# LayerNorm, linear-attention projections and FiLM block: x also loaded transposed, the norm applied behind the k and q products

### What does this kernel compute?

```python
xn = _layernorm(x, norm_scale, norm_bias)        # over the 512 features
q = xn @ Wq + bq;  k = xn @ Wk + bk;  v = xn @ Wv + bv
k = jnp.where(mask, -jnp.inf, k); v = jnp.where(mask, 0.0, v)
q = softmax over the 32 features of a head (16 heads); k = softmax over the 2048 tokens
attn = einsum('bhse,bhsd->bhed', k, v);  y = einsum('bhtd,bhed->bhte', q, attn)
scale, shift = split(silu(emb) @ film_emb_W + film_emb_b)
h = _layernorm(y, film_norm_scale, film_norm_bias) * (1 + scale) + shift
return x + silu(h) @ film_out_W + film_out_b
```

### Which lines change?

The host-side wrapper lays out x a second time, as 128 features by 128 tokens for each chunk of each tile, and it is loaded beside x. TensorE multiplies the raw transposed x. The mean is taken out of the weights instead: for each of Wk and Wq, four matmuls with a matrix of norm_scale/512 in every column give the mean over features in PSUM, and VectorE subtracts it from the scaled weights before they are split. For Wv the same is done later by one matmul. rstd multiplies k and q as VectorE takes them from PSUM, in the instruction that adds the bias row. ScalarE makes z as x times rstd. The low part of the transposed x moves from VectorE to GpSimd, the key mask moves into the instruction of the running maximum and into the bias of the exponential, and the first batch's small work is spread anew over the tiles. The transposes of z are gone; those of the q softmax stay. The six small vectors come as one array, laid out in columns. At the start six small matmuls run on a tile of ones.

```diff
+            def load_xT(b, i, u):
+                sp.dma_start(xT_raw[u].rearrange("p c t -> p (c t)"), xT[b, i]).then_inc(xT_in[u], 16)
...
+            load_w("k", wk)
             load_x(0, 0, 0)
+            load_w("q", wq)
+            load_xT(0, 1, 1)
             load_x(0, 1, 1)
-            load_w("k", wk)
             sp.dma_start(bkq_b["k"], bk.partition_broadcast(P)).then_inc(bkq_in, 16)
+            sp.dma_start(bkq_b["q"], bq.partition_broadcast(P)).then_inc(bkq_in, 16)
             sp.dma_start(mask_i[:, :, :], mask.rearrange("b (p i) -> p b i", i=TILES)).then_inc(mask_in, 16)
-            load_w("q", wq)
-            sp.dma_start(bkq_b["q"], bq.partition_broadcast(P)).then_inc(bkq_in, 16)
             for b in range(B):
                 n0 = b * TILES
...
+                def load_xT_p1(i, u):
+                    sp.wait_ge(xTl_ready, n0 + i - 1)
+                    load_xT(b, i, u)
+                for i in range(2, 4):
+                    load_xT_p1(i, i % 2)
+                    if b == 0 and i == 2:
+                        load_w("v", wv)
...
+                if b + 1 < B:
+                    sp.wait_ge(rs_ready, 2 * b + 2)
+                    load_xT(b + 1, 0, 0)
...
+                    sp.wait_ge(y_done, n0 + TILES)
+                    load_xT(b + 1, 1, 1)
...
+            def xT_low(b, i, u):
+                pool.wait_ge(xTh_ready, b * TILES + i + 1)
+                high, low = xT_at(i, u)
+                g.tensor_tensor(low, xT_raw[u], high.bitcast(F32), ALU.subtract).then_inc(xTl_ready, 1)
...
+                    xT_low(b, 0, 0)
+                    for c in range(1, C):
+                        nb_sum(0, "k", c)
+                    rstd_x(b, 0, 0)
+                    nb_sum(1, "q", 1)
+                    xT_low(b, 1, 1)
+                    for c in range(2, C):
+                        nb_sum(1, "q", c)
+                    split_emb()
+                    xT_low(b, 2, 0)
+                    rstd_x(b, 1, 1)
+                    xT_low(b, 3, 1)
                     q_shift(0, 0)
-                    nb_sum(2, "v", range(1, 2))
+                    rstd_x(b, 2, 0)
...
+                def p1_step(i, u):
+                    if b or i > 2:
+                        xT_low(b, i + 1, 1 - u)
+                    q_shift(i - 1, 1 - u)
+                    rstd_x(b, i + 2, u)
+                    if b == 0 and i in EXTRA["nb_sum"]:
+                        nb_sum(2, "v", i - 2)
+                    if b == 0 and i in EXTRA["ns_sum"]:
+                        ns_sum_v(i - 4)
+                    if b == 0 and i == 9:
+                        cv_masked()
+                    if b == 0 and i in EXTRA["wo_low"]:
+                        wo_low_part(i - 8)
+                    q_norm(i - 2, u)
...
+            def high_part(n, w, c):
+                act.wait_ge(w_centred, n * C + c + 1)
+                a.activation(Wh[w][:, c, :], w_raw[w][:, c, :], ACT.Copy).then_inc(w_high, 1)
...
+            def nb_times(w, c):
+                act.wait_ge(vec_in, 16)
+                act.wait_ge(w_in[w][0 if w == "v" else c], 16)
+                a.activation(nbW[w][c], w_raw[w][:, c, :], ACT.Copy, scale=nb_c[:, c:c + 1]).then_inc(nbW_s, 1)
+            def xT_high(b, i, u):
+                xT_arrived(act, b, i, u)
+                need(act, q_done, b * TILES + (TILES - 4 if isinstance(i, int) and i == TILES - 1 else i - 1))
+                a.activation(xT_at(i, u)[0], xT_raw[u], ACT.Copy).then_inc(xTh_ready, 1)
+            def scale_x(b, i, u):
+                act.wait_ge(rstd_ready, b * TILES + i + 1)
+                a.activation(z32[:, i, :], x_at(b, i, u), ACT.Copy, scale=rstd_c[:, bass.ds(i, 1)]).then_inc(z_ready, 1)
...
+                    silu_emb()
+                    nb_times("k", 0)
+                    xT_high(b, 0, 0)
+                    for c in range(1, C):
+                        nb_times("k", c)
+                    nb_times("q", 0)
+                    high_part(0, "k", 0)
+                    high_part(0, "k", 1)
+                    nb_times("q", 1)
+                    high_part(0, "k", 2)
+                    xT_high(b, 1, 1)
+                    high_part(0, "k", 3)
+                    nb_times("q", 2)
+                    nb_times("q", 3)
+                    high_part(1, "q", 0)
+                    high_part(1, "q", 1)
+                    scale_x(b, 0, 0)
+                    high_part(1, "q", 2)
+                    high_part(1, "q", 3)
+                    xT_high(b, 2, 0)
+                    scale_x(b, 1, 1)
+                    xT_high(b, 3, 1)
                     exp_q(0, 0)
+                    scale_x(b, 2, 0)
+                    scale_x(b, 3, 1)
                 else:
...
                 def p1_step(i, u):
-                    zT_high(i + 1, 1 - u)
-                    if b == 0 and isinstance(i, int) and i == 2:
-                        scale_v()
-                    exp_q(i - 1, 1 - u)
-                    eT_keep(i - 2, u)
-                for i in range(2, 6):
+                    xT_high(b, i + 1, 1 - u)
+                    eT_keep(i - 3, 1 - u)
+                    exp_q(i - 2, u)
+                    scale_x(b, i + 2, u)
...
                     if i >= 2:
                         act.wait_ge(acc_s, n0 + i - 1)
-                    a.activation(PS[:, 4 + i % 2, :], k32[:, i, :], ACT.Exp).then_inc(ek_ready, 1)
+                    a.activation(PS[:, 4 + i % 2, :], k32[:, i, :], ACT.Exp,
+                                 bias=mneg[:, b, i:i + 1]).then_inc(ek_ready, 1)
...
-            def normalize(b, i, u):
-                slot = 2 + i if first_of_next(b, i) else u
+            def k_keep(b, i, u):
+                dve.wait_ge(k_done, b * TILES + i + 1)
                 dve.wait_ge(rstd_ready, b * TILES + i + 1)
-                v.tensor_scalar(z32[:, i, :], x_at(b, i, u), mv[:, slot, 0:1], rstd[:, slot:slot + 1],
-                                ALU.subtract, ALU.mult).then_inc(z_ready, 1)
-            def zT_low(b, i, u):
-                dve.wait_ge(zTh_ready, b * TILES + i + 1)
-                high, low = zT_at(i, u)
-                v.tensor_tensor(low, PS[:, 4 + u, :].rearrange("p (c t) -> p c t", c=C),
-                                high.bitcast(F32), ALU.subtract).then_inc(zTl_ready, 1)
-            def k_out(b, i, u, between=lambda: None):
-                dve.wait_ge(k_done, b * TILES + i + 1)
-                v.scalar_tensor_tensor(out=k32[:, i, :], in0=PS[:, u, :], scalar=mneg[:, b, bass.ds(i, 1)],
-                                       in1=ck_b[:, :], op0=ALU.add, op1=ALU.add).then_inc(k_evac, 1)
-                between()
+                v.scalar_tensor_tensor(out=k32[:, i, :], in0=PS[:, u, :], scalar=rstd_c[:, bass.ds(i, 1)],
+                                       in1=ck_b[:, :], op0=ALU.mult, op1=ALU.add).then_inc(k_evac, 1)
+            def k_max(b, i):
                 dve.wait_ge(k_evac, b * TILES + i + 1)
                 if isinstance(i, int) and i == 0:
                     if b:
                         dve.wait_ge(rrow_done, b)
-                    v.tensor_copy(colbuf[:, :], k32[:, 0, :]).then_inc(kmax_s, 1)
+                    v.tensor_scalar(colbuf[:, :], k32[:, 0, :], mneg[:, b, 0:1], None, ALU.add).then_inc(kmax_s, 1)
                 else:
                     dve.wait_ge(kmax_s, b * TILES + i)
-                    v.tensor_tensor(colbuf[:, :], colbuf[:, :], k32[:, i, :], ALU.max).then_inc(kmax_s, 1)
+                    v.scalar_tensor_tensor(out=colbuf[:, :], in0=k32[:, i, :], scalar=mneg[:, b, bass.ds(i, 1)],
+                                           in1=colbuf[:, :], op0=ALU.add, op1=ALU.max).then_inc(kmax_s, 1)
...
-                v.tensor_tensor(eq[:, i, :], PS[:, 2 + u, :], cq_b[:, :], ALU.add).then_inc(q_evac, 1)
+                v.scalar_tensor_tensor(out=eq[:, i, :], in0=PS[:, 2 + u, :], scalar=rstd_c[:, bass.ds(i, 1)],
+                                       in1=cq_b[:, :], op0=ALU.mult, op1=ALU.add).then_inc(q_evac, 1)
...
+            def centre(n, w, c):
+                v.scalar_tensor_tensor(out=w_raw[w][:, c, :], in0=w_raw[w][:, c, :], scalar=ns_c[:, c:c + 1],
+                                       in1=PS[:, 4 + n, :], op0=ALU.mult, op1=ALU.subtract).then_inc(w_centred, 1)
+            def low_part(n, w, c):
+                dve.wait_ge(w_high, n * C + c + 1)
+                v.tensor_tensor(Wl[w][:, c, :], w_raw[w][:, c, :], Wh[w][:, c, :].bitcast(F32),
+                                ALU.subtract).then_inc(w_low, 1)
+            def centre_and_split(n, w):
...
+                dve.wait_ge(w_mean, n + 1)
+                dve.wait_ge(nbW_s, (n + 1) * C)
+                centre(n, w, 0)
+                for c in range(1, C):
+                    centre(n, w, c)
+                    low_part(n, w, c - 1)
+                low_part(n, w, C - 1)
+            def centre_v(c):
+                dve.wait_ge(w_mean, 3)
```

(185 more changed lines are left out.)

329 lines of the change are left out of this document (138 added, 191 removed).

### Where does the old version spend its time?

The page is one execution under the profiler, slowest core; times in us unless marked ns, Lnnn a source line. Parts: engine busy times, 40 slices in busy tenths (PEclk is TensorE's granted clock), DMA queues, the critical chain, the costliest instruction groups (busy, mean ns, idle before and its releaser), DMA issues.

```text
span 473.8 us, 7470 instructions
## 1 busy us (share of the span) xinstructions
PE 455.4 (96%) x2334; PEld 374.0 (79%) x2334; DVE 341.1 (72%) x605; ACT 214.1 (45%) x415; POOL 277.9 (59%) x328
## 2 busy tenths in 40 slices
PE   3997999999999999999999999999999999999997
PEld 2766788887877678888888878888788888888885
DVE  5779888886899956755664888888778762765553
ACT  4873222222687734645542322222156662555553
POOL 2457644441889713777783344444367990597773
PEclk9998999999999999999999999999999999999999
DMA  8701111100223410344442111111100000043343
GB/s 251 284 24 44 30 43 41 46 22 1 88 68 90 148 53 3 112 132 133 134 132 91 45 46 44 45 28 41 44 1 0 1 1 1 23 141 126 134 133 112
DMA packets 19544, 34.81 MB, mean 73 GB/s; under 512 B 2588, under 2 KB 2872, under 8 KB 19512
## 3 DMA queue, kind: packets, MB, share of 16 engines
q1 hardware_dynamic: 19352, 34.25, 22.5%
q10 hardware_dynamic: 160, 0.14, 0.1%
HBM read 25.99 MB, written 8.39 MB: 73 GB/s over the span
## 4 chain that ended last, share of the span: by engine, by line
PE 77%; DVE 11%; POOL 4%; issue 3%; ACT 2%; DVEq 1%; DMA 1%; ACTq 0%; POOLq 0%
PE PS L1117 20%; PE PS L1119 20%; PE PS L1118 20%; PE PS L1123 8%; PE PS L1338 6%; DVE zT_low L918 2%; DVE z L717 1%; PE PS L1288 1%; DVE ek_low L906 1%; DVE colbuf L914 1%; POOL rstd L365 1%; POOL eq L370 1%; DVE q_max L749 1%; POOL z_low L414 1%; DMA xs<-in_x 1%
## 5 line engine op out<-in xcount | busy, mean ns | idle before, releaser
L674 ACT ACTIVATE z<-PS,filmB,filmA 128x128 f32<-128x128 f32 x128 | 48.1, 456 | 49.1 <-PE PS L1123 49.0
L375 POOL TENSOR_TENSOR exp_q<-exp_q,rq 128x512 f32<-128x512 f32 x26 | 27.3, 1050 | 67.7 <-DVE rq L757 67.7
L414 POOL TENSOR_TENSOR z_low<-z,z_high 128x512 fp32r<-128x512 f32 x32 | 45.7, 1432 | 27.4 <-ACT z_high L593 27.4
L1117 PE MATMUL PS<-Wo_high,ek_high 128*128 128x512 f32 x128 | 53.1, 415 | 0.2 <-DVE ek_low L1086 0.2
L531 ACT ACTIVATE exp_q<-eq 128x512 f32<-128x512 f32 (+1 forms) x32 | 20.2, 631 | 72.4 <-PE PS L1123 53.1
L1117 PE MATMUL PS<-Wk_high,zT_high 128*128 128x512 f32 x120 | 51.0, 425 | 0.1
L1117 PE MATMUL PS<-ek_high,z_high 128*128 128x512 f32 x128 | 50.8, 397 | 0.0
L1119 PE MATMUL PS<-Wo_high,ek_low 128*128 128x512 f32 x128 | 50.3, 393 | 0.0
L1118 PE MATMUL PS<-Wo_low,ek_high 128*128 128x512 f32 x128 | 50.0, 390 | 0.0
L1119 PE MATMUL PS<-ek_high,z_low 128*128 128x512 f32 x128 | 49.9, 390 | 0.0
L1118 PE MATMUL PS<-ek_low,z_high 128*128 128x512 f32 x128 | 49.9, 390 | 0.0
(11 more groups left out here) (152 smaller groups left out, 1056.0 us busy)
## 6 DMA issues: line engine op xcount, KB each, us to landing
xs<-in_x SPq DMA_DIRECT2D x62, 256.0 KB, 2.7
out<-z SPq DMA_DIRECT2D x31, 256.0 KB, 2.1
z<-in_L_cond_film_emb_W SPq DMA_DIRECT2D x16, 256.0 KB, 2.7
k<-in_L_cond_Wk SPq DMA_DIRECT2D x4, 256.0 KB, 4.6
k<-in_L_cond_Wq SPq DMA_DIRECT2D x4, 256.0 KB, 7.6
eq<-in_L_cond_Wv SPq DMA_DIRECT2D x1, 1024.0 KB, 8.7
eq<-in_L_cond_film_out_W SPq DMA_DIRECT2D x1, 1024.0 KB, 8.9
z<-in_x SPq DMA_DIRECT2D x2, 256.0 KB, 2.7
```

Source lines behind the costliest of these rows:

```text
L375: g.tensor_tensor(heads(es[:, :]), heads(es[:, :]), per_head(rq[:, u, :]), ALU.mult).then_inc(en_ready, 1)
L414: g.tensor_tensor(z_l[:, i % RING, :], z32[:, i, :], z_h[:, i % RING, :].bitcast(F32), ALU.subtract).then_inc(zl_ready, 1)
L674: a.activation(s32[:, u, cols], PS[:, T_BANK[u], cols], ACT.Silu, bias=filmB[:, c, b:b + 1], scale=filmA[:, c, b:b + 1]).then_inc(silu_rea ...
L1117: nc.tensor.matmul(out_ps, lh, rh, start=start, stop=False)
```

### How fast was the old version?

| what | value |
|---|---|
| time, median of 3 runs | 475.51 us (475.3 to 475.67) |
| the profiled execution's own time | 475.6 us |
| its span | 473.8 us |
| TensorE (PE) busy | 455.4 us, 96% |
| TensorE weight load (PEld) busy | 374.0 us, 79% |
| VectorE (DVE) busy | 341.1 us, 72% |
| ScalarE (ACT) busy | 214.1 us, 45% |
| GpSimd (POOL) busy | 277.9 us, 59% |
| granted TensorE clock, mean | 0.996 of full speed |
| HBM read, written | 25.99 MB, 8.39 MB |
| share of TensorE in the chain that ended last | 77% |
| first k product of tile 0, of tile 2, of tile 3 of batch 0 | at 9.81, 24.58 and 32.48 us |

### Did it help?

The kernel needs nearly the same time, 0.34% more.

| | before | with the change |
|---|---|---|
| median | 475.67 us | 477.21 us |
| lowest and highest of 19 runs | 475.14, 476.56 us | 475.17, 479.95 us |
| ratio to before, 95% interval | | 1.0034 (1.0019 to 1.0048) |
| span of the profiled execution | 473.8 us | 473.4 us |

The change makes the kernel 0.34% slower. The execution that was profiled after the change is its fastest, 475.17 us, so 2.0 us of the median are not in its trace.

What follows compares the result with a forecast made beforehand. The prediction took TensorE to bound the kernel where the change acts. From 475.5 us it took 12.5 for removed transposes and added 5.5 for the start, giving 468.5 us, range 463.5 to 474.5.

Steps and rivals of the forecast that it cites:

- The price of the transposes: Four transposes of z a tile, 32 tiles: 0.44 us a tile, 14.1 us in all, some 12 to 13 counting.
- That the rest keeps its pace: Rest of the kernel: pace kept, VectorE having less to do in a tile; a tile steps in 6.0 us.
- work moved to GpSimd finds room: Batch 0's first stage: GpSimd has 18.90 us of work in 40 us, so it can take moved work.
- The wait at the first softmax: First transpose of the q softmax: may wait 2 us more, since VectorE's queue is full then.
- The start as a whole: Start of the kernel, with the Wv mean: costs 5 to 6 us.
- The third tile: Start of batch 0: the third tile starts some 3 us later.
- The first product: Start: some 2 us later, as k weights must be summed, centred, rounded and split before it.
- the products reach the faster clock earlier: Start: warm-up should bring forward TensorE's clock rise, which came at 12.31 us, with 0.43 us a product until then.
- the mean of Wv: One added matmul for Wv, later than those for Wk and Wq: 0.9 us, counted in the start's cost.
- the predicted time: Whole kernel: 468.5 us; faster 0.85, within 0.2% 0.07, slower 0.08.
- the forecast's path: Whole kernel: 12.5 us saved by the removed transposes, 5.5 us added at the start, the rest keeping its pace.
- The named way to slower: Every tile: GpSimd, with x's low part queued, hands q late; 0.35 us waits in 28 tiles give 478 us; slower 0.08.

Runs made afterwards that it cites:

- the plain form: The changed kernel with the key mask left out of the running maximum of k, a plain maximum of two tiles: 475.97 us, ratio 1.0007.

### Why was the prediction wrong?

The kernel took 477.21 us in place of 475.67, 1.0034 of the time before, because of the order in which the other engines take their work in batch 0's first stage. The change takes some 14 us of transposes from TensorE and brings new waits for the q softmax, 11.9 us in the profile after, 10.5 of them in batch 0. With the same instructions in another order (in the first four tiles, and the small work behind the softmax product) the kernel took 468.47 us, 8.7 us less.

- **The price of the transposes was right.** 0.44 us for the four transposes of a tile was forecast, 6.0 us a tile. In batch 1, tiles 4 to 11 step 5.93 us (47.40 us for eight) where they stepped 6.46 us (51.70 us).
- **That the rest keeps its pace was the step that failed.** The prediction said that work moved to GpSimd finds room, from GpSimd's total of 18.90 us in 40, and that the rest should keep its pace, since VectorE has less to do. The totals left out in which order an engine takes its work. In batch 0 the tiles step 6.74 us, with GpSimd at 34.57 us of 40, not full. Its product of exp(q) with 1/sum stood behind small work for Wv, the masked bias and Wo, and that behind instructions that cannot start before the last q products are done. With the small work moved behind the product, the kernel took 470.75 us, 6.1 us less, and the eight tiles 49.10 us in place of 53.90.
- **The wait at the first softmax was mis-sized.** 2 us more were allowed for it; it is 6.73 us where it was 0.76, and the granted clock is 0.50, its lower level (1.2 GHz), between 39 and 43 us behind it. VectorE's sum of the first exponential stood behind the statistics of a tile whose x came late. Another order of the first four tiles gave 473.37 us, 4.4 us less, though part of that wait only moved to tile 4 (3.89 us).
- **The start as a whole cost no more than forecast.** 5 to 6 us were forecast, 0.9 of them for a product that comes later; k of tile 4 begins 3.7 us later (47.5 us in place of 43.8), since waits that the kernel before had at its transposes of z (0.81 and 2.05 us) went. The third tile was forecast some 3 us later: its k products begin at 27.20 us against 24.58, 2.6 us later. The first product, forecast 2 us later, is 2.3 us later (12.08 against 9.81). That the products reach the faster clock earlier came true: they start 0.23 us apart from 12.39 us on, where before they started 0.43 us apart up to 13.6 us.
- **Where the 8.7 us are.** An estimate by stretch, with 0.44 us saved a tile: batch 0's tiles 4 to 11 are 3.2 us longer than that and the mean of Wv (0.9 us) would give; tiles 1 to 3 of batch 1 are 2.4 us longer, and the end 1.4 us; the median lies 2.0 us above the profiled execution. So the other order, which reached the predicted time, did it in part by a start shorter than forecast, and not by the forecast's path: that it met 468.5 us is luck.
- **The start has a cost that was not seen.** ScalarE's queue begins with the silu of the embedding, whose 8 KB load lands at 5.9 us in one profile and at 8.3 us in another, and the first product follows it. With the silu moved behind the first weight work, the kernel took 474.74 us, 2.6 us less than the changed kernel, and its runs spread over 2.8 us in place of 4.8. That fits the 2.0 us by which the median lies above the profiled execution, in which the load came early. No profile shows a late load in the changed kernel itself, and its slower executions also had a lower mean clock (down to 0.984, against 0.993 in the profiled one), so how the 2.0 us come about stays open.
- **The named way to slower was near the truth in its place and wrong in its cause.** It said that GpSimd would hand q to TensorE late, with the low part of x in its queue, in every tile. GpSimd does hand it late, but apart from batch 1's first tiles and a short wait at its end only in batch 0. With the low part given back to VectorE the kernel took 477.43 us, no less, and batch 0's tiles stepped 6.80 us.

What stays open: how much of the 6.1 us is that the product has less ahead of it, and how much that it begins before VectorE's running maximum and takes 1.05 us in place of up to 1.50 (up to 1.8 us, by the sums of its instructions from 60 to 102 us). In batch 1's first tiles 2.4 us of new waits (1.03 and 1.41 us) were not tried. Of the 1.4 us at the end, 1.0 us is the last store of 128 KB, which landed after 2.8 us in place of 1.8. It does not follow the change: it landed after 2.7 or 2.8 us in five of the seven profiles of changed kernels and after 1.8 us in the two others.

### What carries over to other kernels?

When work is taken off the busiest engine, ask of each other engine not whether it has room but what stands ahead, in its queue, of the instruction that the busiest engine will wait for, and whether anything ahead of it must itself wait. Put work with no reader nearby behind that instruction. Put a wait for a small, uncertain load behind the work that needs only what has arrived.

### What was not expected of the hardware?

VectorE's running maximum, with both inputs in SBUF, takes 0.68 to 0.69 us in each of its 30 instances before the change, only one of which has a GpSimd instruction beside it, and 0.69 to 1.80 us in the plain form after it, where most fall beside GpSimd's product of exp(q) with 1/sum or its small work. In the changed kernel's batch 1 it is 1.01 us where 0.47 us of GpSimd's product lie beside it and 1.23 us where 0.67 us do; alone it is 0.75 us. GpSimd's product in turn takes 1.05 us, or 1.50 us when it comes second:

```profile
277.00 1.01 DVE L831 SCALAR_TENSOR_TENSOR colbuf<-k,mask_neg,colbuf 128x512 f32<-128x512 f32 x1
...
288.80 1.23 DVE L831 SCALAR_TENSOR_TENSOR colbuf<-k,mask_neg,colbuf 128x512 f32<-128x512 f32 x1
```

The Trainium skill, SBUF — State Buffer, "Who interferes with whom", says that a VectorE instruction with two SBUF inputs contends with a GpSimd instruction that reads SBUF, and that it is the order of issue that decides which of the two is blocked. The trace agrees that either can be the slower one, and that it is the one that begins second; the delay of VectorE's instruction here is some 0.2 us less than the overlap; why is not shown.

The granted clock in the profile does not show the lower clock of the start. In the kernel before it reads 1.00 from 0 to 15 us, while the products up to 13.6 us start 0.43 us apart, which they do at 0.50 in the changed kernel between 41 and 43 us; later ones start 0.23 us apart. An 8 KB load in small pieces, issued third on ScalarE's queue at 1.7 us, landed 4.2 to 6.5 us later in the seven profiles that have it there, while the larger loads kept the DMA engines busy (0.87 of the first 15 us in the changed kernel).
